# Second layer norm moved into the cross attention's stage of a decoder layer

### What is the reference?

```python
x = x + _L0_attn_ref(_layernorm(x), ...)
x = x + _L0_xattn_ref(_layernorm(x), ctx_768, ...)      # the second norm
x = x + _L0_ffn_ref(_layernorm(x), ...)

def _layernorm(x, eps=1e-05):
    m, v = mean(x), var(x)                               # over the 128 features
    return (x - m) / sqrt(v + eps)

def _L0_xattn_ref(x, cond, w_q, w_k, w_v, w_out, b_out): # 16 heads of 64, 64 keys
    q, k, v = x @ w_q, cond @ w_k, cond @ w_v            # split into heads
    attn = softmax(q k^T * 64 ** -0.5)
    return (attn v) @ w_out + b_out
```

### What does the change do?

`norm_and_transpose` is taken out, and its work is written into the streams of `cross_attention`. VectorE sums the rows first, while TensorE and ScalarE turn and copy the weights; the scales and the normalising of groups stand between VectorE's and ScalarE's parts of the weights. Normalised groups have four buffers in place of two, and the turned groups use the four halves of the score banks. TensorE turns the groups after the products that join the weights and before the first `prepare`. GpSimd adds the bias to a quarter once the quarter's groups are normalised, and the add of a tile waits for its own quarter only.

```diff
-def norm_and_transpose(nc, g, stage="ln1"):
...
 def cross_attention(nc, g, w):
...
+        GROUP = 4
+        GROUPS = TILES // GROUP
+        ROWS = 4
...
+        xn = sb("ln2_xn", [P, ROWS, GROUP, D], F32)
...
+        group_bank = lambda i: score[i % 4 // 2][:, i % 2 * 512:i % 2 * 512 + 512]
+        of_group = lambda x, i: x[:, 2 * i:2 * i + 2, PAD:PAD + L]
+        by_batch = lambda bank: bank.rearrange("p (b l) -> p b l", l=L)
...
                 if n:
                     pool.wait_ge(bias_added, n)
+                for k in range(2):
+                    pool.wait_ge(normed[k], n + 1)
                 nc.gpsimd.tensor_tensor(g.x[:, at], g.x[:, at], bo.unsqueeze(1).to_broadcast([P, TILES // 4, D]),
                                         ALU.add).then_inc(bias_added, 1)
...
             nc.scalar.activation(wo16[:, 0], wo, ACT.Copy, scale=WS).then_inc(wo_high, 1)
+
+            def normalise(i):
+                if i >= ROWS:
+                    act.wait_ge(ln_turned, i - ROWS + 1)
+                for m in range(GROUP):
+                    tile = i * GROUP + m
+                    last = nc.scalar.activation(xn[:, i % ROWS, m, :], g.x[:, tile, :], ACT.Identity,
+                                                bias=shift[:, tile:tile + 1], scale=rstd[:, tile:tile + 1])
+                last.then_inc(normed[1], 1)
+
+            act.wait_ge(var_ready, 1)
+            nc.scalar.activation(rstd[:], g.mean_var[:, :, 1], ACT.Sqrt, bias=g.eps5[:]).then_inc(root_ready, 1)
+            act.wait_ge(scales_ready, 1)
+            normalise(1)
             for n, (dst, src) in enumerate(joins):
                 for e in range(2):
                     act.wait_ge(joined, 2 * n + e + 1)
                     nc.scalar.activation(dst[:, 0, e].rearrange("p j d -> p (j d)"), src[e][0:DC, :], ACT.Copy,
                                          scale=1 / WS).then_inc(joined_high, 1)
+                if n == 0:
+                    normalise(3)
+            for i in range(GROUPS):
+                act.wait_ge(ln_turned, i + 1)
+                nc.scalar.activation(of_group(g.xt_hi, i), by_batch(group_bank(i)), ACT.Copy).then_inc(xt_high, 1)
+                if i % 2 == 1 and i + ROWS < GROUPS:
+                    normalise(i + ROWS)
...
         def _(dve):
             step = Chain(dve, dve_steps)
+            ln_step = Chain(dve, ln_steps)
+            for t in range(TILES):
+                ln_step(nc.vector.bn_stats(g.row_sums[:, t, :], g.x[:, t, :]))
+            ln_step.settle()
+            for t in range(TILES):
+                last = nc.vector.bn_aggr(g.mean_var[:, t, :], g.row_sums[:, t, :])
+            last.then_inc(var_ready, 1)
+
+            def scales():
+                dve.wait_ge(root_ready, 1)
...
+            def normalise(i):
+                if i >= ROWS:
+                    dve.wait_ge(ln_turned, i - ROWS + 1)
+                for m in range(GROUP):
+                    tile = i * GROUP + m
+                    last = nc.vector.tensor_scalar(xn[:, i % ROWS, m, :], g.x[:, tile, :], g.mean_var[:, tile, 0:1],
+                                                   rstd[:, tile:tile + 1], ALU.subtract, ALU.mult)
+                last.then_inc(normed[0], 1)
+
             for n in range(4):
+                if n == 2:
+                    scales()
+                    normalise(0)
                 (hi, lo), src, scale = turned_view(n)
                 dve.wait_ge(w_high, n + 1)
...
             nc.vector.scalar_tensor_tensor(out=wo16[:, 1], in0=wo, scalar=WS, in1=wo16[:, 0], op0=ALU.mult,
                                            op1=ALU.subtract).then_inc(w_low, 1)
+            normalise(2)
             for n, (dst, src) in enumerate(joins):
...
+            for i in range(GROUPS):
+                if i % 2 == 0 and i >= 2 and i + ROWS - 2 < GROUPS:
+                    normalise(i + ROWS - 2)
+                dve.wait_ge(xt_high, i + 1)
+                nc.vector.tensor_tensor(of_group(g.xt_lo, i), by_batch(group_bank(i)), of_group(g.xt_hi, i),
+                                        ALU.subtract).then_inc(xt_low, 1)
 
             def add(i):
+                dve.wait_ge(bias_added, i // (TILES // 4) + 1)
                 dve.wait_ge(pv_ready, i + 1)
...
-            dve.wait_ge(bias_added, 4)
...
+            pe.wait_ge(joined_low, 2)
+            for i in range(GROUPS):
+                pe.wait_ge(normed[i % 2], i // 2 + 1)
+                if i >= 4:
+                    pe.wait_ge(xt_low, i - 3)
+                for m in range(GROUP):
+                    last = nc.tensor.transpose(group_bank(i)[:, m * P:m * P + P], xn[:, i % ROWS, m, :], g.ident[:])
+                last.then_inc(ln_turned, 1)
...
             def scores(i):
                 batch, half = i // 2, i % 2
+                if i == 0:
+                    pe.wait_ge(xt_low, GROUPS)
...
-            norm_and_transpose(nc, g, "ln2")
             cross_attention(nc, g, w)
```

More of the change, by code:

```diff
@@ L1847, in cross_attention @@
         rows_summed, rows_known = sem("xa_rows_summed"), sem("xa_rows_known")
+        GROUP = 4
+        GROUPS = TILES // GROUP
+        ROWS = 4
+        rstd = sb("ln2_rstd", [P, TILES], F32)
+        shift = sb("ln2_shift", [P, TILES], F32)
+        xn = sb("ln2_xn", [P, ROWS, GROUP, D], F32)
+        ln_steps, var_ready, root_ready = sem("ln2_steps"), sem("ln2_var_ready"), sem("ln2_root_ready")
+        scales_ready, ln_turned = sem("ln2_scales_ready"), sem("ln2_turned")
+        normed = (sem("ln2_normed_even"), sem("ln2_normed_odd"))
+        xt_high, xt_low = sem("ln2_xt_high"), sem("ln2_xt_low")
+        group_bank = lambda i: score[i % 4 // 2][:, i % 2 * 512:i % 2 * 512 + 512]
+        of_group = lambda x, i: x[:, 2 * i:2 * i + 2, PAD:PAD + L]
+        by_batch = lambda bank: bank.rearrange("p (b l) -> p b l", l=L)
         block = ctx.enter_context(nc.Block())
@@ L1931, in _ @@
             step = Chain(dve, dve_steps)
+            ln_step = Chain(dve, ln_steps)
[7 more added lines that the diff above has]
+                dve.wait_ge(root_ready, 1)
+                ln_step(nc.vector.reciprocal(rstd[:], rstd[:]))
+                ln_step.settle()
+                nc.vector.scalar_tensor_tensor(out=shift[:], in0=g.mean_var[:, :, 0], scalar=-1.0, in1=rstd[:],
+                                               op0=ALU.mult, op1=ALU.mult).then_inc(scales_ready, 1)
+            def normalise(i):
[6 more added lines that the diff above has]
+                last.then_inc(normed[0], 1)
             for n in range(4):
+                if n == 2:
+                    scales()
+                    normalise(0)
                 (hi, lo), src, scale = turned_view(n)
```

### What does the profiler show before the change?

One profiled execution on the slowest core, in us unless ns is written; L12 is line 12 of the kernel. 1 busy time (PEld: TensorE's weight loads), 2 busy tenths in 40 slices (PEclk: granted clock), 3 DMA queues, 4 the chain that ended last, 5 costly groups with the idle time before them and its releaser, 6 DMA issues. The chain is left out here.

```text
span 1200.3 us, 27886 instructions
## 1 busy us (share of the span) xinstructions
PE 853.4 (71%) x10682; PEld 612.2 (51%) x10682; DVE 820.6 (68%) x1830; ACT 598.3 (50%) x1115; POOL 385.1 (32%) x428
## 2 busy tenths in 40 slices
PE   3895774467738899758533679999985539888890
PEld 2553553246634466446422546656655537666660
DVE  6445988969988444736997458888885475555555
ACT  4565541167768343268623455565644315444443
POOL 0134657310010122400000313233233266777771
PEclk9997556569965899878866689999996559999995
DMA  7110000012300566220000300000000101111118
GB/s 222 53 59 36 3 3 1 0 40 65 115 2 3 180 227 229 78 78 2 1 1 1 141 1 1 1 1 1 2 1 20 53 13 44 52 52 53 50 52 217
DMA packets 60757, 64.56 MB, mean 54 GB/s; under 512 B 7321, under 2 KB 54449, under 8 KB 60129
## 3 DMA queue, kind: packets, MB, share of 16 engines
q1 hardware_dynamic: 56096, 53.59, 14.3%
q0 software_dynamic: 4544, 9.32, 2.8%
HBM read 43.36 MB, written 13.24 MB: 47 GB/s over the span
## 5 line engine op out<-in xcount | busy, mean ns | idle before, releaser
L1894 POOL TENSOR_TENSOR xes<-xes,xrs 128x1024 f32<-128x1024 f32 x32 | 60.9, 1902 | 173.1 <-DVE xrs L1973 173.1
L2316 ACT ACTIVATE fh<-ff 128x512 f32<-128x512 f32 x71 | 42.4, 598 | 104.5 <-PE ff L80 103.4
L2278 POOL DMA_INDIRECT ff_y<-fys,fto_row x71 | 75.0, 1056 | 26.6 <-issue 16.8
L2265 POOL DMA_INDIRECT fxg<-ff_rows,ffrom_row x71 | 69.4, 977 | 25.7 <-issue 20.1
L2467 DVE COPY fys<-ff 128x128 f32<-128x128 f32 x71 | 20.7, 291 | 71.5 <-PE ff L2558 71.5
L78 PE MATMUL ff<-fxb,expert_w 128*128 128x128 f16 x284 | 65.4, 230 | 0.0
L80 PE MATMUL ff<-fxb,expert_w 128*128 128x128 f16 x284 | 65.3, 230 | 0.1
L2542 PE MATMUL ff<-fone_hot,fb1h 128*128 x284 | 63.8, 225 | 1.3
L79 PE MATMUL ff<-fxb,expert_w 128*128 128x128 f16 x284 | 63.2, 222 | 0.0
L78 PE MATMUL xscore<-xvw,xpt 128*128 128x128 f16 x256 | 47.3, 227 | 14.0 <-DVE xpt L1986 14.0
L1986 DVE TENSOR_TENSOR xpt<-xturned,xpt 128x1024 f16<-128x1024 f32 x32 | 39.2, 1224 | 25.7 <-ACT xpt L1919 25.7
(11 more groups left out here) (500 smaller groups left out, 3535.5 us busy)
## 6 DMA issues: line engine op xcount, KB each, us to landing
toep<-fir_rows SPq DMA_DIRECT2D x32, 646.0 KB, 4.0
expert_halves<-expert_half SPq DMA_DIRECT2D x8, 512.0 KB, 2.6
wide_ak<-ak SPq DMA_DIRECT2D x64, 64.0 KB, 2.4
expert_w<-expert_halves SPq DMA_DIRECT2D x4, 1024.0 KB, 7.8
arena<-ff_y SPq DMA_DIRECT2D x8, 512.0 KB, 7.2
x_tok<-in_x SPq DMA_DIRECT2D x4, 512.0 KB, 4.9
expert_raw<-in_L_ffn_w SPq DMA_DIRECT2D x4, 512.0 KB, 7.0
expert_raw<-in_L_ffn_w SPq DMA_DIRECT2D x8, 256.0 KB, 6.9
```

Of the source, the lines that this page charges most:

```text
L1894: nc.gpsimd.tensor_tensor(heads(es, i), heads(es, i), rs[:, i % DEEP].unsqueeze(2).to_broadcast([P, XH, SKV]), ALU.mult).then_inc(p_ready, 1)
L2265: nc.gpsimd.indirect_dma_start(xg[:, b % XBUF], None, rows_store.ap(), bass.IndirectOffsetOnAxis(from_row[:, b:b + 1], axis=0)).then_inc(g ...
L2278: nc.gpsimd.indirect_dma_start(y_store.ap(), bass.IndirectOffsetOnAxis(to_row[:, b:b + 1], axis=0), ys[:, b % YBUF], None).then_inc(scatte ...
L2316: nc.scalar.activation(h32[:, b % 2].rearrange("p c n -> p (c n)"), ph[b % HBUF][:], ACT.Gelu, scale=1 / WS).then_inc(gelu_ready, 1)
```

### How long did it take before?

| what | before |
|---|---|
| time, median of 3 runs | 1198.79 us |
| the profiled execution: its time | 1202.09 us |
| the profiled execution: its span | 1200.3 us |
| TensorE's mean granted clock | 0.817 |
| busy: TensorE | 853.4 us (71%) |
| busy: VectorE | 820.6 us (68%) |
| busy: ScalarE | 598.3 us (50%) |
| busy: GpSimd | 385.1 us (32%) |

### What was predicted before the run?

VectorE's order of work was taken as the bound: 637.15 + 31.7 us of work + 1.5 us of waits, then key products, put the first score 11 us sooner; 1198.8 - 11.3 gives 1187.5 us, range 1182.5 to 1193.0 us.

### Faster or slower?

The changed kernel takes 1189.42 us (median of 7 runs, 1187.95 to 1192.39) against 1198.79 us (median of 7, 1195.13 to 1200.53). The profiled execution took 1190.54 us with a span of 1188.8 us.

What follows compares the result with a forecast made beforehand.

Steps and rivals of the forecast that it cites:

- VectorE's order of work: From the second norm's first row sum to the last split of joined weights, this order sets the time: 42.9 us before.
- Turns under the row sums: Weights' turns and copies laid under VectorE's row statistics, where VectorE had waited 3.4 us for the first turned weights.
- 1.5 us of waits: VectorE's waits left between first row sum and last split, in place of 11.2 us before.
- 31.7 us of VectorE's busy time: VectorE's work between first row sum and last split; no sizable work removed, so VectorE ends near 670.4 us.
- the 12.1 us of before: Key products before the first score: start near 669 us, same 12.1 us, first score near 681 us, 11 us sooner.
- the 2 us that the forecast allowed for the clock: TensorE's clock, 0.50 in two of three stretches, may be granted earlier or later by denser turns: plus or minus 2 us.
- 11.3 us: Whole gain taken off the kernel's time: 1198.8 - 11.3 gives 1187.5 us.
- the stated range: Whole kernel's time expected between 1182.5 and 1193.0 us.
- the likeliest: Whole kernel's time expected at 1187.5 us; chances 0.93 faster, 0.05 within 0.2%, 0.02 slower.
- The loop behind it: The loop after the first score shifts as a whole, with the first score 11 us sooner.
- The fear that bias adds eat the gain: GpSimd's adds beside the normalising double VectorE's splits and normalising, using up the gain: about 1202 us; chance of slower 0.02.

### Why was the prediction right, and what it sized too high?

The kernel became 9.0 us faster (7.1 to 11.0; 1198.79 to 1189.42 us). The main cause is that VectorE, which sets the pace of this part, waits less: its idle time between the first row sum of the second norm and the last split of weights or activations fell from 11.16 us (10.50 in a second trace) to 2.51 us (the same in a second trace), with 30 to 32 us of work in all four. With the changed kernel's order put back alone, norm first and then the weights, still in one stage and with four buffers, VectorE was idle for 6.54 us and only 2.3 us of gain were left (0.1 to 4.3).

- **What bounds the change's part.** The forecast named VectorE's order of work. It holds: with one stage but the old order, and TensorE told to turn weights only after the last split of x, a wait of 3.12 us for the first turned weights was left, where the kernel before had 3.42 us. The boundary of before was a barrier for all engines (GpSimd, idle for 148.58 us, began the new stage only 0.32 us after VectorE's last split of x), so the new order needs it gone: TensorE could not have turned weights under the row sums across it.
- **Turns under the row sums.** The forecast let TensorE's turns and ScalarE's copies of the weights run under VectorE's row statistics. In the changed trace ScalarE's last copy of weights ends at 643.02 us, the statistics at 646.12 us, and the first split of weights starts with no wait. With that overlap alone, and the norm left in one piece behind the joined weights, the kernel was 7.4 us faster than before (4.9 to 9.8).
- **How much waiting stays.** The forecast left 1.5 us of waits; 2.51 us were measured, 0.64 and 0.95 us of it before the last two splits of joined weights and 0.80 us at the last two groups. Here the term was too small by 1.0 us.
- **Work that was no work.** The forecast counted 31.7 us of VectorE's busy time as work that moves over whole. Part of it was a hold: a split of the output weights took 2.88 us beside a GpSimd bias add and 1.21 us in a second trace of the same kernel, where the add waited instead. In the changed kernel the adds hold up that split (1.89 us) and one normalising operation (1316 ns against a median of 334), so 0.69 + 0.98 = 1.67 us of hold moved over with the work. With the adds held until the norm is done, these fell to 1.20 us and at most 344 ns, and the stretch from 33.45 to 31.59 us.
- **Key products.** These multiply the context with the joined weights, ahead of the first score. The forecast had TensorE start them 1.4 us ahead of VectorE's end and then take the 12.1 us of before. The start was 1.6 us ahead. They took 11.1 us in one trace, where 0.50 of the clock was granted up to 671.0 us, 0.99 from there to 674.5 us and 0.50 again behind it, and 12.1 us in another, at 0.50 all through. What decides between the two is not shown. The 0.9 us between them lie within the 2 us that the forecast allowed for the clock.
- **The sum.** 11.3 us were taken off the time, though the forecast's own terms give 11.0 us (a first score near 681.1 us in place of 692.1 us); no row stands behind the other 0.3 us. The stretch to the first score of the attention gives 11.9 us in the first pair of traces and 8.7 us in the second: waits 8.65 and 7.99 us, VectorE's busy time +0.78 and -0.88 us, key products sooner by 2.50 and 1.59 us. So the near match of the first pair is in part luck: 0.9 us of faster clock under its key products and 0.78 us less work of VectorE, which the forecast did not have, made up for the 1.0 us of waits too many. What was off is the size: one trace of before, which was long by 2.3 us up to the first score (1.67 us of it the held split), was taken for all of its runs. The time of 1189.42 us lies in the stated range, 1.9 us above the likeliest.
- **The loop behind it.** The forecast had it shift as a whole. From the first score to the end both traces of the first pair take 508.2 us, and those of the second 507.0 us before and 508.4 us after the change.
- **The fear that bias adds eat the gain.** They do cost, 1.86 us of VectorE's stretch, but they held two operations, not all. The 1202 us that the forecast gave for this were not worked out from rows: they lie 14.5 us above the likeliest time, where the four adds last 4 x 2.35 = 9.4 us in all.

Open: how the gain divides between the overlap with the row sums and the normalising put between the parts of the weights. The traces give the second 4.4 to 5.3 us, the times about 1.6 us with overlapping intervals. Likewise two buffers in place of four lengthened the stretch by 5.5 us, but only one time was taken, 1190.74 us.

### What carries over to other kernels?

Where two stages run one after the other and one engine works in both, list that engine's waits in each: what the other stage's independent work can fill is the gain, here about 8 us of 11, and the engines that feed it must have their part done ahead, with enough buffers to run ahead in. Read busy time with care where an operation is longer than its equals, as it may be holding still. A few microseconds out of one trace need a second trace before they are a forecast.

### What did the runs show of the hardware that was not expected?

In these traces a GpSimd add with two SBUF inputs and a VectorE operation with two SBUF inputs do not run side by side, one waits for the other's end. In the changed kernel an add ran from 651.34 to 653.68 us, and the split of wo that started at 652.87 us ended at 654.76 us, 1.08 us after the add; alone it takes 1.20 us. A split with one input in PSUM, 651.74 to 652.95 us beside the same add, took its usual 1.21 us. The timeline of GpSimd in the changed kernel, first and third add:

```profile
651.34 2.34 POOL L1806 TENSOR_TENSOR x_tok<-x_tok,arena 128x1024 f32<-128x1024 f32 x1 [13.23 <-ACT ln_xn L1829]
...
664.44 2.35 POOL L1806 TENSOR_TENSOR x_tok<-x_tok,arena 128x1024 f32<-128x1024 f32 x1 [5.33 <-DVE ln_xn L1890]
```

The third add ends at 666.79 us, and the held normalise, which reads one SBUF tensor and writes SBUF, ends at 665.56 + 1.316 = 666.88 us.

The Trainium skill, page "SBUF — State Buffer", section "Who interferes with whom", says that VectorE's second port pair is GpSimd's only one, that it is an exclusive lock which the first to issue keeps for the whole instruction, and that VectorE wants it for two SBUF inputs or in a two-port mode such as `tensor_scalar` can enter. The traces agree: 1.89 against 1.20 us, and 1316 against 334 ns, beside the adds and without them.

Who wins is not fixed. In the two traces of before the last add's record begins 0.55 to 0.57 us ahead of the split of wo; once the split waited (2.88 us), once the add did (3.97 us in place of 2.36).
